# Three banks in rotation for scores and for maxima, and the last three stages in one block

**Trace summary.** The page is one execution under the profiler, slowest core; times in us unless marked ns, Lnnn a source line. Parts: engine busy times, 40 slices in busy tenths (PEclk is TensorE's granted clock), DMA queues, the critical chain, the costliest instruction groups (busy, mean ns, idle before and its releaser), DMA issues. The chain is left out here.

```text
span 3915.1 us, 48881 instructions
## 1 busy us (share of the span) xinstructions
PE 3467.5 (89%) x17344; PEld 1602.1 (41%) x17345; DVE 1159.6 (30%) x2148; ACT 954.5 (24%) x1970; POOL 403.1 (10%) x417
## 2 busy tenths in 40 slices
PE   6893999799999998999999799996899989999990
PEld 3452777544444443323233254442344434333440
DVE  4544666403021213666566230000000000000004
ACT  2221555311010200555555211110111111111110
POOL 1100111102020100000000013430000000000007
PEclk8996889899999996999999889997999999999995
DMA  4329877411010102121211501104746473767528
GB/s 138 116 91 213 179 166 167 151 42 70 0 70 11 38 16 59 32 68 50 73 50 58 196 1 61 50 23 179 293 158 230 155 294 126 264 242 268 204 91 257
DMA packets 239490, 484.62 MB, mean 124 GB/s; under 512 B 63543, under 2 KB 64359, under 8 KB 239308
## 3 DMA queue, kind: packets, MB, share of 16 engines
q1 hardware_dynamic: 226028, 452.11, 35.6%
q0 software_dynamic: 10240, 26.67, 2.1%
q10 hardware_dynamic: 3040, 3.44, 0.3%
HBM read 369.16 MB, written 122.92 MB: 126 GB/s over the span
## 5 line engine op out<-in xcount | busy, mean ns | idle before, releaser
L1206 DVE TENSOR_REDUCE d_raw<-d_psM 128x1 f32<-128x512 f32 x512 | 329.9, 686 | 238.5 <-PE d_psM L1034 238.5
L1034 PE MATMUL d_psM<-d_k,d_q 32*128 32x512 f32 x1024 | 367.3, 682 | 22.2 <-DMA d_v<-v 12.0
L1151 ACT ACTIVATE d_p<-d_psS 128x512 f32<-128x512 f32 x512 | 277.8, 595 | 250.6 <-PE d_psS L1058 249.5
L2308 DVE TENSOR_TENSOR g_h<-g_silu,g_psU 128x512 f32<-128x512 f32 x92 | 63.2, 687 | 749.5 <-PE g_psU L2149 439.4
L1071 PE MATMUL d_psO<-d_p,d_v 128*32 128x512 f32 x1024 | 271.8, 608 | 3.4 <-ACT d_p L1151 0.3
L1071 PE MATMUL d_psO<-d_p,d_ones 128*32 128x512 f32 x1024 | 271.7, 610 | 0.0
L1058 PE MATMUL d_psS<-d_q,d_k 32*128 32x512 f32 x1024 | 267.9, 601 | 0.0
L1596 PE MATMUL c_psM<-c_xnT,c_w 128*128 128x512 f32 x512 | 223.1, 598 | 3.7 <-ACT c_xnT L1446 3.7
L1605 PE MATMUL c_psA<-c_w,c_hT 128*128 128x512 f32 x512 | 220.4, 592 | 0.0
L2149 PE MATMUL g_psG<-g_wg,g_xT 128*128 128x512 f32 x480 | 219.3, 600 | 0.0
L2198 PE MATMUL g_psD<-g_wd,g_hT 128*128 128x512 f32 x480 | 217.5, 596 | 0.0
(11 more groups left out here) (246 smaller groups left out, 5239.4 us busy)
## 6 DMA issues: line engine op xcount, KB each, us to landing
g_wg<-L_ffn_wg SPq DMA_DIRECT2D x32, 2048.0 KB, 8.2
g_wu<-L_ffn_wu SPq DMA_DIRECT2D x32, 2048.0 KB, 11.8
g_wd<-L_ffn_wd SPq DMA_DIRECT2D x32, 2048.0 KB, 13.6
xbuf<-d_zeros SPq DMA_DIRECT2D x16, 1280.0 KB, 7.0
g_x<-xbuf SPq DMA_DIRECT2D x33, 512.0 KB, 10.2
out_e<-g_y SPq DMA_DIRECT2D x32, 512.0 KB, 10.0
b_kA<-k SPq DMA_DIRECT2D x64, 220.5 KB
k<-a_pieces SPq DMA_DIRECT2D x8, 1323.0 KB, 4.8
```

What stands on the lines that cost most here:

```text
L1034: pe.matmul(psM[a][:], Q[p // 2][r, c * P:(c + 1) * P], K[p // 2][r, h * BANK:(h + 1) * BANK], start=True, stop=True, tile_position=(r.sta ...
L1151: act.activation(probs[a][i % 2][:], psS[a][i % 2][:], ACT.Exp).then_inc(exp_done[a], 1)
L1206: dve.tensor_reduce(raw[:, g, a, c, h:h + 1], psM[a][:], AX.X, ALU.max).then_inc(max_taken, 1)
```

**Starting point.**

- median of three runs: 3920.44 us
- the profiled execution, its span: 3916.87 us, 3915.1 us
- busy TensorE, VectorE, ScalarE, GpSimd: 3467.5, 1159.6, 954.5, 403.1 us
- TensorE busy in 1600:1700, 1700:1800, 1800:1900, 1900:2000, 2000:2100 us: 98.44, 95.30, 95.30, 98.02, 98.83 us
- TensorE busy in 2600:2700 us, and in 2650:2700 us: 64.21, 16.30 us
- bytes in 2650:2700 us: 314 GB/s, DMA share 0.86
- last store of the experts issued, first gather of the last stage: 3814.55, 3818.92 us

**Computes.**

```python
# whole attention: 16 heads of 32, 1024 tokens of each image
dots = einsum('bhqd,bhkd->bhqk', q, k) * SCALE
out = einsum('bhqk,bhkd->bhqd', softmax(dots, axis=-1), v) @ w_out
t = t + out
# experts: 2048 tokens, 32 experts in 8 groups, 4 per token, hidden 1024, capacity 320
shared = silu(xf @ sg) * (xf @ su) @ sd
...                                   # top 4 experts of the top 4 groups; gates = softmax of their scores
buf[e, position] = xf[token]          # where the position is below the capacity
h = silu(buf @ wg[e]) * (buf @ wu[e]); out_e = h @ wd[e]
routed[token] += out_e[e, position] * gate
t = t + shared + routed
```

**Change tried.** In the whole attention, scores and maxima have three banks each, taken in rotation over both heads and over the steps of a loop body. `since` gives how many fills ago a fill's bank was used: 3, or another distance up to 5 for the first three fills of a body of four steps. One semaphore counts the exponentials of both heads. Routing, experts and combining share one block. They share tiles too: the weight buffers of the odd experts hold the shared expert's weights first, those of the even ones the projection's input and the normalised tokens; the expert's rows and hidden values lie in tiles of `route`; the sums stay in `T1`. The ends of the stages are replaced by waits for single semaphores. Lines that are only indented otherwise are left out.

```diff
@@ whole_attention: banks, semaphores @@
+    RING = 3
...
-        psS = [[ctx.enter_context(nc.psum_tensor(f"d_psS{a}{i}", [P, BANK], F32)) for i in range(2)] for a in range(2)]
-        psM = [ctx.enter_context(nc.psum_tensor(f"d_psM{i}", [P, BANK], F32)) for i in range(2)]
+        psS, psM = ([ctx.enter_context(nc.psum_tensor(f"d_ps{n}{i}", [P, BANK], F32)) for i in range(RING)] for n in "SM")
...
-        s_full, exp_done = ([sem(f"{n}{a}") for a in range(2)] for n in ("s_full", "exp_done"))
+        s_full, exp_done = sem("s_full"), sem("exp_done")
...
+        PER_STEP = 2 * F
+        LONGEST = 5
+        def bank(p, n):
+            return (p * PER_STEP + n) % RING
+        def since(p, n):
+            local, around = p * PER_STEP + n, SLOTS * PER_STEP
+            return RING if local >= RING else next(d for d in range(1, LONGEST + 1) if (around + local - d) % around % RING == local % RING)
@@ TensorE @@
-                    pe.wait_ge(max_taken, s * MAXES + n + 1)
-                    pe.matmul(psM[a][:], Q[p // 2][r, c * P:(c + 1) * P], K[p // 2][r, h * BANK:(h + 1) * BANK],
+                    pe.wait_ge(max_taken, s * MAXES + n + 1 + LONGEST - since(p, n))
+                    pe.matmul(psM[bank(p, n)][:], Q[p // 2][r, c * P:(c + 1) * P], K[p // 2][r, h * BANK:(h + 1) * BANK],
...
-                    pe.wait_ge(exp_done[a], s * F + i + 1)
-                    pe.matmul(psS[a][i % 2][:], ones_b[r, :], maxQ[p // 2][r, g * BANK:(g + 1) * BANK],
+                    pe.wait_ge(exp_done, s * PER_STEP + n + 1 + LONGEST - since(p, n))
+                    pe.matmul(psS[bank(p, n)][:], ones_b[r, :], maxQ[p // 2][r, g * BANK:(g + 1) * BANK],
...
-                    for a in range(2):
-                        pe.wait_ge(exp_done[a], s * F + i + 3)
+                    pe.wait_ge(exp_done, s * PER_STEP + 2 * i + 2 + LONGEST)
@@ VectorE @@
-                dve.sem_inc(max_taken, 2)
+                dve.sem_inc(max_taken, LONGEST)
...
-                    dve.tensor_reduce(raw[:, g, a, c, h:h + 1], psM[a][:], AX.X, ALU.max).then_inc(max_taken, 1)
+                    dve.tensor_reduce(raw[:, g, a, c, h:h + 1], psM[bank(p, n)][:], AX.X, ALU.max).then_inc(max_taken, 1)
@@ route @@
-        T1, Z = sb("t1", [P, TILES, D]), sb("z", [P, TILES, D])
+    (oT0, zLow, zHigh), (SG, SU, SD) = weights
+    T1 = sb("t1", [P, TILES, D])
+    Z = [half[:, k, :] for half in (zLow[:].rearrange("p c (a n) -> p (c a) n", n=D), zHigh[:]) for k in range(TILES // 2)]
...
-                for q in range(QUARTERS):
-                    sp.wait_ge(t_in[q], 16)
-                    sp.wait_ge(acc_ready, T * (q + 1))
-                    sp.dma_start(scr["acc"][q * QUARTER:(q + 1) * QUARTER, :].rearrange("(k p) d -> p k d", p=P),
-                                 T1[:, q * T:(q + 1) * T, :]).then_inc(acc_stored, 16)
-                sp.wait_ge(acc_stored, 16 * QUARTERS)
...
-                pool.wait_ge(scattered, 16 * CHOICES)
@@ experts @@
-        WG, WU = ([sb(f"{n}{p}", [P, DC, HIDDEN]) for p in range(2)] for n in ("wg", "wu"))
-        WD = [sb(f"wd{p}", [P, HIDDEN // P, D]) for p in range(2)]
+    WG, WU, WD = ([weights[p][i] for p in range(2)] for i in range(3))
...
+    whole = shared["turned"][:].rearrange("p c n -> p (c n)")
+    X = [part(whole, (BLOCKS, D)) for _ in range(2)]
+    xT = [part(whole, (DC, CAP)) for _ in range(2)]
+    silu, H = ([part(whole, (HALF,)) for _ in range(2)] for _ in range(2))
+    whole, taken[0] = shared["hidden"][:].rearrange("p c n -> p (c n)"), 0
+    Y = [part(whole, (BLOCKS, D)) for _ in range(2)]
+    hT = [part(whole, (MC, P)) for _ in range(2)]
...
+        for done, n in (shared["g_full"], shared["u_full"], shared["scattered"]):
+            sp.wait_ge(done, n)
+        sp.wait_ge(shared["rows_ready"], 1)
...
+            if first and p == 1:
+                sp.wait_ge(*shared["d_full"])
+            elif not first:
                 sp.wait_ge(d_full, BLOCKS * (e - 1))
...
-                for p in range(2):
-                    sp.wait_ge(y_stored[p], 32 * PAIRS + 32)
...
+        for p in range(2):
+            rows_in(p, p)
...
+        pe.wait_ge(shared["rows_ready"], 1)
         turn_rows(0, 0, 0, 0, FILLS)
+        pe.wait_ge(*shared["u_taken"])
+        pe.wait_ge(*shared["d_taken"])
...
+        act.wait_ge(shared["rows_ready"], 1)
...
+        dve.wait_ge(*shared["d_full"])
@@ combine @@
-        acc = ctx.enter_context(nc.sbuf_tensor("h_acc", [P, TILES, D], F32))
+    acc = shared["T1"]
+    rows = [tile[:].rearrange("p c (a n) -> p (c a) n", n=D) for tile in (G, U)] + [Dn[:]]
...
-                for g in range(TILES // GROUP):
-                    sp.dma_start(acc[:, g * GROUP:(g + 1) * GROUP, :], scr["acc"][g * GROUP * P:(g + 1) * GROUP * P, :]
-                                 .rearrange("(k p) d -> p k d", p=P)).then_inc(acc_in[g], 16)
...
+        for done, n in y_stored:
+            pool.wait_ge(done, n)
...
+        dve.wait_ge(*shared["acc_ready"])
@@ build @@
-        route(nc, t, scr, slot, weight, row_tiles)
-        experts(nc, t, scr, row_tiles)
-        combine(nc, t, scr, slot, weight, out)
+        weights = [[ctx.enter_context(nc.sbuf_tensor(f"w{n}{p}", shape, F32)) for n, shape in (
+            ("g", [P, DC, HIDDEN]), ("u", [P, DC, HIDDEN]), ("d", [P, HIDDEN // P, D]))] for p in range(2)]
+        with nc.Block() as block:
+            shared = route(nc, ctx, block, t, scr, weights, slot, weight, row_tiles)
+            y_stored = experts(nc, ctx, block, t, scr, weights, row_tiles, shared)
+            combine(nc, ctx, block, scr, weights[0], slot, weight, shared, y_stored, out)
```

More of the change, by code:

```diff
@@ L1645, in _, with route @@
                 body(CHUNKS - 1, False)
-def route(nc, t, scr, slot, weight, row_tiles):
+def route(nc, ctx, block, t, scr, weights, slot, weight, row_tiles):
     QUARTER = BANK
@@ new lines, in _, with hidden, lower @@
+    @block.scalar
+    def _(act):
+        for dst, src in CONSTS:
+            act.dma_start(dst, src).then_inc(consts_in, 16)
+        act.sem_inc(g_taken, 2)
+        act.sem_inc(u_taken, 2)
+        act.sem_inc(d_taken, 2)
+        for n in range(QUARTERS * DC):
+            q, c = divmod(n, DC)
+            act.wait_ge(t_full, n + 1)
+            act.copy(zT[:, c, q * BANK:(q + 1) * BANK], psG[c % 2][:]).then_inc(zT_ready, 1)
+        def hidden(q, m):
+            n = q * HC + m
+            act.wait_ge(g_full, n + 1)
+            if m >= 2:
+                act.wait_ge(h_ready, n - 1)
+            elif not isinstance(q, int):
+                act.wait_ge(h_ready, q * HC)
+            act.activation(sg[m % 2][:], psG[m % 2][:], ACT.Silu).then_inc(g_taken, 1)
+            act.wait_ge(u_full, n + 1)
+            act.copy(up[m % 2][:], psU[m % 2][:]).then_inc(u_taken, 1)
+        def lower(q):
+            for k in range(T):
+                n = q * T + k
+                act.wait_ge(d_full, n + 1)
+                if k >= 2:
+                    act.wait_ge(acc_ready, n - 1)
+                elif not isinstance(q, int):
+                    act.wait_ge(acc_ready, q * T)
+                act.copy(dn[k % 2][:], psA[k % 2][:]).then_inc(d_taken, 1)
+        for m in range(HC):
+            hidden(0, m)
+        act.wait_ge(diff_ready, 1)
+        act.activation(gates, diff, ACT.Exp).then_inc(exp_ready, 1)
+        lower(0)
+        with act.Fori(1, QUARTERS) as q:
+            for m in range(HC):
+                hidden(q, m)
+            lower(q)
@@ new lines, in _ @@
+    @block.gpsimd
+    def _(pool):
+        pool.wait_ge(consts_set, 3)
+        for q in range(QUARTERS):
+            pool.wait_ge(ln_step, q * LN + LN)
+            cols = slice(q * T, (q + 1) * T)
+            pool.tensor_tensor(rstd[:, cols], ve[:, cols], expo[:, cols], ALU.pow).then_inc(rstd_ready, 1)
+        pool.wait_ge(cent_step, 3)
+        pool.tensor_tensor(cent_r[:], cent_n[:], expo[0:NC, 0:1], ALU.pow).then_inc(cent_power, 1)
+        pool.wait_ge(cent_power, 1)
+        pool.wait_ge(step, 3)
+        pool.tensor_tensor(inv[:], n2[:], expo[:], ALU.pow).then_inc(inv_ready, 1)
+        done = 0
+        for q in range(QUARTERS):
+            for m in range(HC):
+                pool.wait_ge(u_taken, q * HC + m + 3)
+                if q:
+                    pool.wait_ge(d_full, q * T)
+                pool.tensor_tensor(hT[:, m, :], sg[m % 2][:], up[m % 2][:], ALU.mult).then_inc(h_ready, 1)
+                if q == 1 and m == 0:
+                    pool.wait_ge(rows_ready, 1)
+                for i in range(done, min(done + SCATTERS, CHOICES) if q else 0):
+                    pool.indirect_dma_start(scr["xbuf"], bass.IndirectOffsetOnAxis(to_row[:, i:i + 1], 0),
+                                            Z[i // TOP], None, bounds_check=EXPERTS * STRIDE - 1,
+                                            oob_is_err=False).then_inc(scattered, 16)
+                    done = i + 1
+            for k in range(T):
+                pool.wait_ge(d_taken, q * T + k + 3)
```

(149 more changed lines are left out.)

1017 lines of the change are left out of this document (402 added, 615 removed).

**After the run.** The edit saved 1.5% of the run time.

The changed kernel took 3862.61 us (3860.12 to 3866.22, 4 runs) against 3922.32 us beside it: 0.9851 of the time before, 95% interval [0.9834, 0.9868], or 59.7 us less. Its profiled execution has a span of 3863.0 us, 52.1 us less than the one before; the traces account for these 52.1 us, and the rest of the 59.7 us is scatter between executions.

The account below looks back on a forecast made before the run. TensorE was taken to bound the whole attention, and GpSimd's 64 gathers the gathering. Turns, opening maxima, the stretch from routing to experts and the gathering summed as 3920 - 38 - 2 - 33 - 3 = 3844 us, range 3812 to 3880.

Parts of the forecast that it names:

- The third bank of the maxima ends a wait that hid in busy time: Attention turns: the second maxima fill waits 0.2 us for its bank inside TensorE's busy time; three banks remove the wait.
- 0.16 us for each of 240 turns, 38 us: Attention turns with maxima: the mean turn falls from 2.33 to about 2.17 us, 38 us gained in all.
- The scores give up a bank: Attention: scores then need the previous turn's first exponential, said to be ready in time; slower case 0.4 us a turn, chance 0.02.
- The margin of 0.48 us: Attention scores: the first exponential of the turn before is done near 1852.82 us, 0.48 us ahead of the next turn.
- The opening maxima at 2 us: Start of the attention: the opening maxima were to give 2 us more.
- 33 us between routing and experts, all by asking early: Last shared product to first expert: rows and weights asked for from about 2621 us; about 5 us of transposes stay.
- the last wait of 5.30 us: TensorE's wait just before the first expert's weights product at 2688.28 us, part of the stretch forecast to gain 33 us.
- 3 us at the gathering: Before the gathering: dropping stored and reloaded sums and one barrier gives about 3 us; GpSimd's 64 gathers stay the bound.

**Why the prediction was right, and which of its terms were not.**

The prediction was 3844 us with a range of 3812 to 3880; the kernel takes 3862.6 us. Its direction and its range held, and of the 76 us forecast 59.7 us came (0.9851 of before, interval [0.9834, 0.9868]). **The main cause is two gains of like size in two places.** The changed attention alone took 3891.8 us, 0.9927 of the kernel before; the one block alone took 3890.2 us, again 0.9927. In the traces the attention gains 13.2 us in the opening maxima and 16.1 us in the turns, and the one block gains 27 us of the 32.9 us between the last shared product and the first expert. The other 5.5 us there are a pause of TensorE that went with the changed attention, and the 7.5 us that the experts took longer came with it too. So each half is worth 27 to 28 us in the traces.

That the total lay in the range is in part luck. The turns gave 22 us less than forecast, the experts took back 7.5 us that were in no term, and the opening maxima gave 11 us more than forecast.

**The third bank of the maxima ends a wait that hid in busy time: right.** The prediction read from turns of 2.18 and 2.38 us that the second maxima fill waits for its bank while TensorE counts as busy. With three banks those turns take 2.17 us. With everything else changed and only the maxima back on two banks they take 2.38 us again and the opening 46.5 us, though one semaphore still counts both heads; so the bank makes the gain, not the fewer waits.

**0.16 us for each of 240 turns, 38 us: the step that missed.** The 0.16 us came from a mean over five turns (2.33 us), all of whose excess over 2.17 us was taken for this wait. One of the five, turn 9 of its step, takes 2.52 us before and after: in it TensorE must start a new sum in the output's bank, which ScalarE has first to empty. In the trace before ScalarE's last copy out of that bank ends at 1856.86 us and the weighing starts at 1857.00, 0.34 us later in its turn than in the turn ahead; in the trace after the same wait is listed 15 times, 3.9 us in all (d_psO for d_sums, below). Without that turn's 0.35 us the excess is 0.086 us a turn and the term 21 us. An ordinary step fell from 38.47 to 37.05 us, 1.42 us, where 2.56 us had been forecast; fifteen such steps make 21 us too.

**"The scores give up a bank" at no price: wrong in the first turns of a step.** The margin of 0.48 us was read from a turn that weighs values. Turn 0 of a step has nothing to weigh and lasts 1.09 us, so the second scores fill of turn 1 comes before the first exponential of turn 0 is done. ScalarE is also late there: it copies the sums of the step before until 1898.46 us. The changed kernel, at the start of a step (start, duration, engine, line, [idle before]; PE L1063 begins a scores fill, ACT L1163 takes exponentials):

```profile
1897.15 0.39 PE L1063 MATMUL d_psS<-d_maxQ,d_ones_b 32*128 32x512 bf16 x2
...
1897.88 0.58 ACT L1155 COPY d_sums<-d_psO 64x512 f32<-64x512 f32 x1
...
1898.24 0.37 PE L1063 MATMUL d_psS<-d_maxQ,d_ones_b 32*128 32x512 bf16 x1
...
1898.51 1.09 ACT L1163 ACTIVATE d_p<-d_psS 128x512 f32<-128x512 f32 x2
1899.17 0.39 PE L1063 MATMUL d_psS<-d_maxQ,d_ones_b 32*128 32x512 bf16 x1 [0.56 <-ACT d_p L1163]
```

In the list of TensorE's waits between 1600 and 2140 us (us in total, times, longest) the maxima's wait for VectorE, 6.2 us in 14 times before, is gone, and the first line is new. The last two, in turns 9 and 15, were hardly listed before (0.2 us and nothing), though turn 9 took the same 2.52 us and turn 15 more, 3.59 us instead of 3.49, so they are no new cost:

```profile
PE d_psS L1063 <- ACT d_p L1163: 9.8, 14, 1.7
PE d_psS L1063 <- issue: 6.3, 2, 3.2
PE d_psO L1082 <- ACT d_sums L1155: 3.9, 15, 0.3
PE d_psO L1082 <- ACT d_p L1163: 3.3, 14, 0.3
```

Turn 1 still gained (3.47 to 3.17 us), because before it waited for VectorE; in the last step, which fills no maxima, it lost 0.64 us. The price is higher behind a jump of the loop, at the start of the ninth step: turn 1 takes 5.3 to 5.4 us in the three kernels with two scores banks a head and 6.2 to 6.4 us in the five with three in rotation. There the wait is 1.66 us in the changed kernel and stands behind a table load of 1.28 us on ScalarE. The turns gained 16.1 us over the whole attention: 14.4 in ten ordinary steps, 2.3 in the five at the starts and ends of the loop's bodies, and -0.7 in the last. That three scores banks are the price of three for the maxima is no choice here: 3 and 3, with one for the output and one for the turned maxima, are eight. The Trainium skill, PSUM — Partial Sum Buffer, Specifications (TRN2), states 8 banks per partition; the kernel's tiles fill just these.

**The opening maxima at 2 us: too small by 11.** The prediction gave the opening 2 us and no reason for so little. In it, behind 12.16 us of idling, TensorE runs at the lower of its two levels (granted clock 0.50, 1.2 GHz) and VectorE idles: with two banks a pair of reductions started every 2.85 us with 1.56 us of idle time, because fill, reduction and the next fill of one bank follow each other. With three banks the same 2.85 us hold three reductions:

```profile
1515.12 1.29 DVE L1217 TENSOR_REDUCE d_raw<-d_psM 128x1 f32<-128x512 f32 x2 [0.46 <-PE d_psM L1046]
1516.83 0.69 DVE L1217 TENSOR_REDUCE d_raw<-d_psM 128x1 f32<-128x512 f32 x1 [0.42 <-PE d_psM L1046]
1517.97 1.29 DVE L1217 TENSOR_REDUCE d_raw<-d_psM 128x1 f32<-128x512 f32 x2 [0.45 <-PE d_psM L1046]
```

The kernel before (VectorE's reductions are L1206 there) has pairs only:

```profile
1514.74 1.29 DVE L1206 TENSOR_REDUCE d_raw<-d_psM 128x1 f32<-128x512 f32 x2 [1.57 <-PE d_psM L1034]
1517.60 1.29 DVE L1206 TENSOR_REDUCE d_raw<-d_psM 128x1 f32<-128x512 f32 x2 [1.56 <-PE d_psM L1034]
```

That is 1.43 us down to 0.95 us a fill at best; the 13.2 us over 32 fills are 0.41 each.

**33 us between routing and experts, all by asking early: 32.9 us came, but early asking made 8.3 of them.** The prediction gave all of it to requests sent while the last shared products run, and counted the last wait of 5.30 us with it. Four kernels with the changed attention, each one step on from the last, divide the gain. With routing and experts in blocks of their own the first gate product begins 32.5 us behind the last shared product; in one block, with the requests in the old order and sent only when the products are done, 24.8 us; with the new order as well, 13.3 us; with the requests sent early, 5.0 us. So 7.7 us are the end of a block (the first request for rows leaves 7.9 us behind the last shared product with separate blocks, 0.1 us behind it in one), 11.5 us the order of requests and 8.3 us early asking, 27.5 us together. The rest, 5.5 us, is the step from 38.0 to 32.5 us that the changed attention alone makes. With the one block and the old attention the gate product came 10.8 us behind, with a pause of 6.05 us before it, so the one block does not take that wait away.

The order is what the prediction had not looked at. Before, the second expert's rows are asked for behind 6 MB of the first expert's weights, and TensorE, which turns rows of both experts before the first product, waits for them (rows of the first expert, then of the second):

```profile
2663.09 2.55 PE L2137 MATMUL g_psX<-g_ident,g_x 64*128 64x64 f32 x12 [12.76 <-DMA g_x<-xbuf]
2681.28 1.70 PE L2137 MATMUL g_psX<-g_ident,g_x 64*128 64x64 f32 x8 [15.64 <-DMA g_x<-xbuf]
```

With only that order changed in the kernel before, the gate product came 23.6 us behind instead of 38.0, and the time fell to 3905.9 us beside 3919.0 (0.9967, [0.9957, 0.9977]). The Trainium skill, DMA: Bandwidth & Descriptors, Queues, rings and completion order, states that each DMA engine takes up descriptors in ring order. The 15.64 us wait behind the weights agrees with it, and so does its absence where the rows are asked for first.

**3 us at the gathering: 0.9 us.** The first gather starts 4.0 us after the last store is issued instead of 4.4, and the gathering takes 95.7 us instead of 96.2. GpSimd's 64 gathers bound it in both, as forecast; sums that no longer go to memory and back bought nothing.

**Not in the sum: the experts took 7.5 us longer.** From one expert's gate product to the next's the two traces agree within 0.12 us in 22 of 31 intervals; the other nine differ by 0.6 to 1.8 us, and most of these are longer after. Six of the nine are intervals of 16 to 20 us, those of experts with few rows, against 57 us of the others. One such place, before and after, in stretches (start and end, length, busy of TensorE and its weight loads, VectorE, ScalarE, GpSimd, granted clock, DMA share, GB/s):

```profile
3346.00:3363.40 17.40, 15.08 (x68) 5.71 (x66) 1.36 (x2) 3.74 (x8) 0.00 (x0) 0.90 1.04 394
3363.40:3371.00 7.60, 7.56 (x34) 2.59 (x35) 0.36 (x1) 0.97 (x2) 0.00 (x0) 1.00 1.02 409
```

```profile
3291.00:3308.30 17.30, 13.15 (x66) 5.05 (x64) 1.36 (x2) 3.62 (x8) 0.00 (x0) 1.00 1.04 389
3308.30:3316.00 7.70, 7.69 (x28) 2.55 (x30) 0.00 (x0) 1.14 (x2) 0.00 (x0) 0.78 1.02 409
```

Both have a spell at the lower clock. Before, it falls into the small expert and takes up time in which TensorE would else wait for rows; after, TensorE first waits 2.27 us for rows and then the spell falls on the gate product (5.35 us instead of 3.65). The earlier start isn't its reason: with the one block and the old attention the experts took 1111.7 us, with the new attention and the old blocks 1119.1 us. In eight traces, one of each kernel, they took 1111.3 to 1112.9 us with the old attention (three) and 1114.8 to 1120.3 us with the single semaphores and three scores banks of the new one (five, one of them with two maxima banks). What of the attention reaches so far isn't settled.

**What to carry to other kernels.**

A matmul that waited for a bank in the shadow of others was here in no list of waits, but for turn 1 of a step: look for turns of unequal length, and subtract the floor from each kind of turn by itself, not from a mean. When a ring gives up a bank, check its margin in the shortest turn (the first of a step, the first behind a loop's jump), not in the typical one. Before stages are joined to start loads earlier, look at what stands ahead of the small load that everyone waits for: here its place in the queue was worth 14.4 us to the first product in the kernel before, 13 us in its time, and could be had by moving a few lines. And when two parts are changed at once, run each alone: here 5.5 us of the gain between two stages belonged to a stage that ends some 470 us earlier.

**What the runs showed of the hardware that I had not expected.**

A pause of 5 to 6 us that the profile gives to no wait stands before the first gate product in three kernels (5.30, 6.05 and 4.97 us) and in none of the five others. All three have the old attention, which ends some 470 us earlier, and it appears both with separate blocks (5.30, 4.97) and in one block (6.05). At this place the program branches to the code for the expert's size.

The lists of DMA queues over these pauses say more. In each of the three the pause holds one packet on queue 8 and one on queue 14, both of a kind that the profile calls instruction, here in the kernel before (2682.98 to 2688.28 us; packets, MB, share):

```profile
q8 instruction: 1, 0.02, 1.3%
q14 instruction: 1, 0.01, 0.4%
```

The five kernels without the pause have none in the 6 to 7 us ahead of their first gate product. The two pauses under "issue" of 2.9 and 3.3 us at the jumps of the attention's loop hold such packets too (2.9 us: one on queue 8, two on queue 14). Such packets are few: these two queues have 182 of them in the 3915 us of the kernel before. So the pause goes with what the profile books as instruction transfers; that they are its cause was not tried. That the changed attention, with code of another length, shifts where such a load falls is a guess, and whether it is also behind the longer experts is open.

In the place shown above the spell at the lower clock cost nothing where it met a wait for transfers (from gate product to gate product 17.1 us before, 17.2 us after) and 1.7 us where it met products. Two executions can therefore differ by several us in the experts with the same instructions and almost the same transfers, and this is as large as some of the terms weighed here.
